# Two-ahead order of the heads in batches 1 to 3 of a decoder layer, with the q and k weights loaded by head

### What is the reference?

```python
k, v, r = mix(x, mk) @ Wk, mix(x, mv) @ Wv, sigmoid(mix(x, mr) @ Wr)
x1 = layernorm(x + (r * wkv(decay, first, k, v)) @ Wo)
sim = (ctx @ Wq.T) @ (ctx @ Wk.T).T / (sqrt(32) * 4)          # per batch
A = sigmoid(sim) * (sim >= kth_largest(sim, 153))
adj = (1 - g) * x1 + g * (A + A.T) / 2
x2 = layernorm(adj)                 # and once more ahead of q, k, v
q, k = rope(h @ wq + bq), rope(h @ wk + bk)                    # 16 heads of 128
p = softmax(causal(q @ k.T / sqrt(128)))
y = x2 + (p @ (h @ wv + bv)) @ wo + bo
out = layernorm(y + moe(layernorm(y)))   # top 2 of 4 experts, gelu
```

### What does the change do?

In batches 1 to 3 a group runs in four slots on every engine. In the slot of head n TensorE makes the scores of n, weights the values of n - 1, projects q and k of n + 2 (a part of k behind the transposes of n) and transposes the probabilities of n, in the order A, B, C of the banks. The last group has no further heads and puts parts of its output projection there. The values of a group come at its start. The q and k weights of groups 1 to 3 come in eight loads, one for each head and matrix. On VectorE the reciprocal of the mixer stands behind the rotation of the third head, and most of the striking out at the end of the group. Batch 0 keeps its order. The numbers of strikes and of halvings for each batch are those of before.

```diff
@@ -70,7 +70,7 @@
                 ("start", "keys", "scored0", "weighed1", "weighed2", "scored3", "again", "out"),
                 ("start", "keys", "scored0", "weighed1", "weighed2", "scored3", "again", "out"),
                 ("start", "keys", "scored0", "weighed0", "scored3", "again", "out"))[g]
-    return ("start", "weighed0", "weighed1", "weighed2", "weighed3", "out")
+    return ("values0", "slot1" if g > 0 else "slot0", "slot3", "out0", "out1", "out2")
 
 
 def rounds(b, g):
@@ -79,9 +79,8 @@
         return 0, (0,) * GH, (0,) * GH, 0
     if b == 0:
         return 1, (1, 1, 1, 0), (1, 1, 1, 2), 1
-    if g == 0:
-        return 0, (1, 1, 1, 0), (0, 1, 0, 1), 0
-    return 1, (1, 1, 1, 0), (1, 1, 1, 1), 1
+    return ((1, (1, 0, 0, 0), (0, 0, 0, 2), 0), (2, (1, 1, 0, 0), (0, 0, 0, 5), 0), (2, (1, 1, 0, 0), (0, 0, 0, 5), 0),
+            (2, (1, 1, 1, 1), (0, 0, 0, 4), 0))[g]
 
 
 def product_bank(j):
@@ -477,6 +477,14 @@
                     sp.wait_ge((s_h1, s_y, s_h1, s_y)[i], (16 * b + 8, 20 * b + 8, 16 * b + 12, 20 * b + 16)[i])
                 sp.dma_start(w2[:, SLOTS[i], :, :, :].bitcast(F32), w_d[st_, i]).then_inc(s_wld[SLOTS[i]], 16)
 
+            def load_heads(b, g, heads):
+                for hh in heads:
+                    cols = slice(hh * P, (hh + 1) * P)
+                    for a in range(2):
+                        sp.wait_ge(s_QK, 8 * (NG * b + g - 1) + 8 + 2 * hh + a + 1)
+                        sp.dma_start(w2[:, a, :, :, cols].bitcast(F32), w_d[g, 1 + a][:, :, :, cols]).then_inc(s_wqk_head[hh], 16)
             for b in range(B):
                 more = b + 1 < B
                 if b > 0:
@@ -488,11 +496,16 @@
                     for i in range(1, 4):
                         load_set(b, 0, i)
                 for g in range(1, NG):
+                    if b > 0:
+                        load_heads(b, g, (0, 1))
                     load_set(b, g, 0)
                     if b > 0 and g == 1:
                         store_out(b - 1)
-                    for i in range(1, 3):
-                        load_set(b, g, i)
+                    if b > 0:
+                        load_heads(b, g, (2, 3))
+                    else:
+                        for i in range(1, 3):
+                            load_set(b, g, i)
                     if more:
                         load_chain(4 * b + 4 + g)
                     load_set(b, g, 3)
...
+            def slots_of_group(b, g, more):
+                G = b * NG + g
+                if g == 0:
+                    sines(4 * G, 0)
+                    sines(4 * G, 1)
+                    sines(4 * G + 1, 0)
+                    sines(4 * G + 1, 1)
+                    root(("out", b - 1))
+                if more:
+                    ev_products(4 * b + 4 + g)
+                for hh in range(GH):
+                    m, n = 4 * g + hh, 4 * G + hh
+                    if hh > 0:
+                        if m + 1 < HEADS:
+                            sines(n + 1, 1)
+                        head_lo(n - 1, hh - 1)
+                    if m + 2 < HEADS:
+                        sines(n + 2, 0)
+                    if more and hh == 1:
+                        sum_products(4 * b + 4 + g)
+                if g < NG - 1:
+                    sines(4 * G + 5, 1)
+                head_lo(4 * G + 3, 3)
...
             def pt_out(n):
-                act.wait_ge(s_T, 3 * n + 1)
-                nc.scalar.copy(PT[2], ps[:, SC, 0:2 * P]).then_inc(s_PT, 1)
-                act.wait_ge(s_T, 3 * n + 2)
-                nc.scalar.copy(PT13, ps[:, SB, :]).then_inc(s_PT, 1)
-                act.wait_ge(s_T, 3 * n + 3)
-                nc.scalar.copy(PT[0], ps[:, SA, :]).then_inc(s_PT, 1)
+                for i, part in enumerate("CBA" if n < HEADS else "ABC"):
+                    act.wait_ge(s_T, 3 * n + i + 1)
+                    if part == "A":
+                        nc.scalar.copy(PT[0], ps[:, SA, :]).then_inc(s_PT, 1)
+                    elif part == "B":
+                        nc.scalar.copy(PT13, ps[:, SB, :]).then_inc(s_PT, 1)
+                    else:
+                        nc.scalar.copy(PT[2], ps[:, SC, 0:2 * P]).then_inc(s_PT, 1)
 
...
+            def slots_of_group(b, g, more):
+                G = b * NG + g
+                at = counts(b, g)
+                def values_out(t):
+                    act.wait_ge(s_V, 4 * G + 4 + t + 1)
+                    nc.scalar.copy(Vg[:, t, :], ps[:, PJ + t, :]).then_inc(s_Ve, 1)
+                if g == 0:
+                    for hh in range(2):
+                        swapped(G, g, hh, 0)
+                        if more and hh == 0:
+                            exponentials(4 * b + 4)
+                        swapped(G, g, hh, 1)
+                values_out(0)
+                if "values0" in at:
+                    count(b + 1)
+                values_out(1)
+                if more and g > 0:
+                    exponentials(4 * b + 4 + g)
+                values_out(2)
+                for hh in range(GH):
+                    m, n = 4 * g + hh, 4 * G + hh
+                    G2, g2, h2 = (G, g, hh + 2) if hh < 2 else (G + 1, g + 1, hh - 2)
+                    exps(n)
+                    if hh == 0:
+                        values_out(3)
+                    else:
+                        ot_out(n - 1, g, hh - 1)
+                    if f"slot{hh}" in at:
+                        count(b + 1)
+                    if m + 2 < HEADS:
+                        swapped(G2, g2, h2, 0)
+                    pt_out(n)
+                    if m + 2 < HEADS:
+                        swapped(G2, g2, h2, 1)
+                if "out0" in at:
+                    count(b + 1)
+                ot_out(4 * G + 3, g, 3)
+                if "out1" in at:
+                    count(b + 1)
+                if "out2" in at:
+                    count(b + 1)
 
...
+            def slots_of_group(b, g, more):
+                G = b * NG + g
+                at = counts(b, g)
+                def values_out(t):
+                    act.wait_ge(s_V, 4 * G + 4 + t + 1)
+                    nc.scalar.copy(Vg[:, t, :], ps[:, PJ + t, :]).then_inc(s_Ve, 1)
+                if g == 0:
+                    for hh in range(2):
+                        swapped(G, g, hh, 0)
+                        if more and hh == 0:
+                            exponentials(4 * b + 4)
+                        swapped(G, g, hh, 1)
+                values_out(0)
+                if "values0" in at:
+                    count(b + 1)
+                values_out(1)
+                if more and g > 0:
+                    exponentials(4 * b + 4 + g)
+                values_out(2)
+                for hh in range(GH):
+                    m, n = 4 * g + hh, 4 * G + hh
+                    G2, g2, h2 = (G, g, hh + 2) if hh < 2 else (G + 1, g + 1, hh - 2)
+                    exps(n)
+                    if hh == 0:
+                        values_out(3)
+                    else:
+                        ot_out(n - 1, g, hh - 1)
+                    if f"slot{hh}" in at:
+                        count(b + 1)
+                    if m + 2 < HEADS:
+                        swapped(G2, g2, h2, 0)
+                    pt_out(n)
+                    if m + 2 < HEADS:
+                        swapped(G2, g2, h2, 1)
+                if "out0" in at:
+                    count(b + 1)
+                ot_out(4 * G + 3, g, 3)
+                if "out1" in at:
+                    count(b + 1)
+                if "out2" in at:
+                    count(b + 1)
 
             act.wait_ge(s_omm, 1)
             context_out(0)
@@ -843,6 +930,9 @@
             for b in range(B):
                 more = b + 1 < B
                 for g in range(NG):
+                    if b > 0:
+                        slots_of_group(b, g, more)
+                        continue
                     G = b * NG + g
                     n0 = 4 * g + 4
                     at = counts(b, g)
@@ -1129,6 +1219,61 @@
                 for t in range(TC):
                     v.tensor_tensor(h[:, t, :], x2[:, t, :], bo[:, :], ALU.add)
 
+            def slots_of_group(b, g, more):
+                G, k = b * NG + g, b + 1
+                START, BEFORE, AFTER, _ = rounds(b, g)
+                at = counts(b, g)
+                if more:
+                    exponents(4 * k + g)
+                if g == 0:
+                    for hh in range(2):
+                        rotate(G, g, hh, 0)
+                        rotate(G, g, hh, 1)
+                    moments(h)
+                search(k, START)
+                if "values0" in at:
+                    decide(k)
+                for hh in range(GH):
+                    m, n = 4 * g + hh, 4 * G + hh
+                    G1, g1, h1 = (G, g, hh + 1) if hh < 3 else (G + 1, g + 1, 0)
+                    G2, g2, h2 = (G, g, hh + 2) if hh < 2 else (G + 1, g + 1, hh - 2)
+                    keys = hh > 0 and m + 1 < HEADS
```

(187 more changed lines are left out.)

### What did one profiled run look like?

The page is one execution under the profiler, slowest core; times in us unless marked ns, Lnnn a source line. Parts: engine busy times, 40 slices in busy tenths (PEclk is TensorE's granted clock), DMA queues, the critical chain, the costliest instruction groups (busy, mean ns, idle before and its releaser), DMA issues.

```text
span 1902.6 us, 22060 instructions
## 1 busy us (share of the span) xinstructions
PE 1777.0 (93%) x7392; PEld 1274.8 (67%) x7392; DVE 1331.6 (70%) x2654; ACT 976.2 (51%) x1958; POOL 691.4 (36%) x468
## 2 busy tenths in 40 slices
PE   8997988998989899999999999999999999999898
PEld 3433466676756676777767877777767877777576
DVE  6998887878776669878776598877865353434422
ACT  5656365656654446656644465665642344444322
POOL 3677433535563523323322233333312222222122
PEclk9997999999999999999999999999999999999899
DMA  7757534254374644233254533323343442332341
GB/s 294 282 204 281 211 146 171 81 194 165 118 297 149 236 174 160 101 149 138 101 221 155 215 111 149 133 106 149 150 160 133 177 155 89 133 133 89 133 148 51
DMA packets 38416, 306.68 MB, mean 161 GB/s; under 512 B 4624, under 2 KB 5008, under 8 KB 20640
## 3 DMA queue, kind: packets, MB, share of 16 engines
q1 hardware_dynamic: 35712, 286.36, 40.2%
q10 hardware_dynamic: 2592, 18.93, 2.8%
HBM read 230.82 MB, written 74.45 MB: 160 GB/s over the span
## 4 chain that ended last, share of the span: by engine, by line
PE 59%; DVE 17%; ACT 7%; DVEq 7%; POOL 5%; issue 3%; DMA 2%; ACTq 1%; POOLq 0%; SPq 0%
PE ps L1421 13%; PE ps L1423 12%; PE ps L1422 12%; PE ps L1466 7%; PE ps L1498 4%; POOL sh L557 3%; PE ps L1402 3%; DVEq L112 2%; PE ps L1413 2%; DVE qk L980 2%; DVE m L109 2%; PE ps L1564 2%; DVE PrPT L1004 2%; ACT signs L736 1%; DVE wkv L1094 1%
## 5 line engine op out<-in xcount | busy, mean ns | idle before, releaser
L1421 PE MATMUL ps<-xh,w 128*128 128x512 f32 x768 | 304.7, 397 | 5.9 <-ACT rc L888 2.7
L557 POOL TENSOR_TENSOR sh<-sh,rope 128x512 f32<-128x512 f32 x128 | 185.4, 1449 | 324.4 <-ACT sh L775 271.4
L1422 PE MATMUL ps<-xl,w 128*128 128x512 f32 x768 | 300.2, 391 | 0.0
L1423 PE MATMUL ps<-xh,w 128*128 128x512 f32 x768 | 300.0, 391 | 0.0
L784 ACT ACTIVATE PrPT<-ps,nmax 128x128 f32<-128x128 f32 (+3 forms) x256 | 132.6, 526 | 140.4 <-DVE nmax L996 139.5
L736 ACT ACTIVATE signs<-tk,cand,sgn 128x512 bf16<-128x512 f32 x186 | 150.4, 813 | 78.7 <-DVE cand L1035 62.3
L1466 PE MATMUL ps<-qk 128*128 128x128 f32 (+3 forms) x512 | 172.6, 457 | 19.3 <-DVE qk L980 19.3
L1421 PE MATMUL ps<-w,oh 128*128 128x512 f32 x448 | 183.7, 410 | 6.5 <-POOL ol L578 3.7
L573 POOL TENSOR_TENSOR ol<-of,oh 128x512 fp32r<-128x512 f32 x64 | 83.8, 1310 | 262.5 <-ACT oh L799 262.5
L1421 PEld LDWEIGHTS ps<-xh,w 128*128 128x128 f32 x768 | 144.5, 188 | 49.9 <-issue 9.8
L1423 PE MATMUL ps<-w,ol 128*128 128x512 f32 x448 | 175.0, 391 | 0.0
(11 more groups left out here) (197 smaller groups left out, 3643.9 us busy)
## 6 DMA issues: line engine op xcount, KB each, us to landing
w<-w_scratch SPq DMA_DIRECT2D x78, 2048.0 KB, 7.9
w_scratch<-w SPq DMA_DIRECT2D x18, 2048.0 KB, 10.5
ws<-in_wset SPq DMA_DIRECT2D x36, 512.0 KB, 5.9
kvr_scratch<-h SPq DMA_DIRECT2D x48, 256.0 KB, 6.5
w_scratch<-w ACTq DMA_DIRECT2D x6, 2048.0 KB, 12.1
wkv<-kvr_scratch SPq DMA_DIRECT2D x16, 768.0 KB, 5.2
qk<-in_wset ACTq DMA_DIRECT2D x10, 512.0 KB, 6.1
sim_scratch<-simst SPq DMA_DIRECT2D x4, 1024.0 KB, 9.3
```

Source lines behind the costliest of these rows:

```text
L557: tt(sh[:, a, :], sh[:, a, :], rope[:, 1, :], ALU.mult).then_inc(s_rs, 1)
L1421: mm(dst, ah, bh, start=start, stop=False, skip_group_check=True)
L1422: mm(dst, ah, bl, start=False, stop=False, skip_group_check=True)
L1423: ins = mm(dst, al, bh, start=False, stop=stop, skip_group_check=True)
```

### How long did it take before?

| | |
|---|---|
| median of three | 1913.01 us |
| profiled execution, its own time | 1904.6 us |
| its span | 1902.6 us |
| TensorE busy | 1777.0 us (93%) |
| VectorE busy | 1331.6 us (70%) |
| ScalarE busy | 976.2 us (51%) |
| GpSimd busy | 691.4 us (36%) |
| granted TensorE clock, mean | 0.983 |

### What was predicted before the run?

TensorE, nearly full, was taken to bound the kernel; 15 us won in batches 1 and 2 plus 2 us in batch 3 gave 1913 - 17 = 1896 us, taken as 1895 us, between 1882 and 1908.

### Faster or slower?

The edit hardly moved the run time (-0.43%).

The changed kernel took 1900.22 us in the median of 20 runs (1893.33 to 1906.77), the kernel before 1908.74 us (1902.04 to 1913.99): a ratio of 0.9957, 95% interval 0.9943 to 0.9971. That is 8.5 us less in the medians. The profiled executions have spans of 1902.6 us before and 1897.4 us after, 5.2 us apart.

The account below looks back on a forecast made before the run.

Parts of the forecast that it names:

- The waits for rotations and for evicted transposes should go, those for probabilities nearly.: TensorE's idle time ahead of a head's scores (0.81 us) and transposes (0.79 us): the first two vanish, probability waits nearly.
- The 2.5 us between a group of batches 1 and 2 and one of batch 3 is latency, as VectorE also strikes and halves.: Groups of four heads, 71.6 against 69.1 us: VectorE's work for the next batch makes rotation and softmax late for TensorE.
- Batches 1 and 2 win back 2.5 us in three groups each, 15 us.: Three groups in each of batches 1 and 2 win back the 2.5 us latency: 6 x 2.5 = 15 us.
- The last group of a batch gains nothing.: Last group has no heads to project, only shorter output-projection pieces as filler; nothing was counted for it.
- Batch 3 can win little, 2 us.: Batch 3's four groups win 0.5 us each, 2 us.
- The q and k weights come in time.: 512 KB loads by head: even at three times 7.9 us per byte, a group's loads fit in 70 us, some 30 us early.
- The strongest way to the other side: VectorE's and ScalarE's fixed orders delay heads; every group of three batches loses 1 us, 1925 us; chance of slower 0.12.

### Why was the prediction right, and where its steps were not?

The kernel became 8.5 us faster (1908.74 to 1900.22 us, ratio 0.9957), in the forecast direction and within the range of 1882 to 1908 us, but with half of the 17 us that were worked out. That 1900.22 us lies only 5 us from the 1895 us forecast is partly luck: the sum started from 1913.01 us, the median of three runs, where 20 runs of the same kernel have 1908.74 us.

**The main cause.** With q and k projected two heads ahead and the weighting of the values moved behind the next scores, TensorE projects where it had waited for ScalarE's eviction of the transposes and for rotated operands. In batch 3, where VectorE does nothing for a next batch, this takes 0.4 us off every head (11.77 to 11.37 us from scores to scores) and 5.9 us off the batch (397.0 to 391.1 us), of which an estimated 1.5 us is the clock. With the new order but VectorE's strikes and reciprocal where they had stood, batch 3 gained 4.2 us as well, with as much time at half clock as before; so there it is the order, and not the placing. In batches 1 and 2 the order pays only together with the new placing: with the strikes and the reciprocal put back the kernel took 1930.83 us, 26.5 us more than before, with 40.7 us of waits for normalised probabilities where the changed kernel has 12.6 us. The loads by head have no part in it: with them alone the time was 1904.07 us against 1904.32 us. Not shown is what the new placing would do in the old order.

**"The waits for rotations and for evicted transposes should go, those for probabilities nearly."** The first two went in batches 1 to 3, but for 1.9 us ahead of projections. Those for probabilities did not: 12.6 us in these batches against 9.7 us before. And 12.4 us of waits for the addition of a finished group came new, so that these waits together were 26.7 us before and 26.9 us after.

**"The 2.5 us between a group of batches 1 and 2 and one of batch 3 is latency, as VectorE also strikes and halves."** In part. Without the strikes the old order's groups took 70.15 us in place of 71.6 us, so the strikes are 1.5 us of it; what makes the other 1 us stays open.

**"Batches 1 and 2 win back 2.5 us in three groups each, 15 us."** This step failed, and it is the most mis-sized term. In the profiled executions batch 1 gained 3.2 us and batch 2 lost 1.2 us, 2.0 us together. The mechanism was right, but the sum let the 2.5 us vanish though VectorE kept all its work. Three of the four middle groups gained 1.6 to 2.5 us (71.6 to 69.1, 69.3 and 70.1 us), the fourth nothing, with a fall of the clock in it, since VectorE, with up to five strikes at the group's end, comes late to the addition of the output, for which TensorE then waits 1.2 to 2.4 us. Without these strikes the middle groups took 67.7 us against 70.15 us in the old order, 2.4 us less. In the first group the normalising of the previous batch's output, 4.8 us on VectorE, stands ahead of head 2's maxima, and TensorE waits 3.6 us. Moving it behind head 3 took that wait away, and the kernel to 1892.1 us (ratio 0.9920 to its kernel before at 1904.59 us), although part of the lateness came back at the group's end. By the medians that is 4 us less than the changed kernel, by the ratios 7 us.

**"The last group of a batch gains nothing."** It lost: with the moved projections set off it took 74.7 us in batches 1 and 2 where it had taken 71.6 and 72.2 us. TensorE waits 2.4 us for the addition at the group's start, the clock falls there for 3.4 us, and the pieces of the output projection are too short to cover the softmax of the group's third head, for which it waits 2.1 us. Without the strikes the first wait and the fall were gone, the last was 1.4 us, and the group took 69.8 us against 70.2 us: then the step holds. In batch 3 the loss is 0.3 us.

**"Batch 3 can win little, 2 us."** It won 5.9 us: 3.0 us in the stretch with the first group, 1.7 and 1.4 us in the middle groups (69.5 and 69.1 to 67.7 us), and -0.3 us in the last. I had taken 69.1 us as nearly the floor, though it still held the handover from the transposes to the weighting in every head. About 1.5 us of it is the clock, as the kernel before had half the clock in the first stretch for 6.8 us and the changed one for 3.4 us.

**"The q and k weights come in time."** Right: 7.0 us to landing, and no wait.

**The clock, which no step had.** The mean granted clock was 0.983 before and 0.976 after. At two levels, 1.0 and 0.5, that is 2 x 0.017 x 1902.6 = 65 us and 2 x 0.024 x 1897.4 = 91 us at half the clock. One fall of 3.4 us costs about 1.5 us: a group of batch 0, with unchanged code and the same waits, took 78.9 us with one and 77.4 us without. By these numbers the 26 us more cost an estimated 11 to 12 us in the profiled pair, as much as the gain that is missing there (17 - 5.2 us). By the same price, and with the time at half clock made equal, the estimate is a gain of 6.2, 6.3 and 4.4 us in batches 1, 2 and 3, 17 us in all. That this is the forecast sum is luck in part, as its parts are not the forecast ones: the middle groups gained less than 2.5 us, batch 3 more than 2 us, and the last groups of batches 1 and 2 lost. The clock's price also fits runs of one and the same kernel: of four runs of the changed kernel without strikes three took 1878.89 to 1879.96 us at a clock of 0.978 to 0.979, and one 1870.79 us at 0.983; by the price above 0.005 of clock is an estimated 8 us. The old order without strikes took 1885.94 us at 0.983, so that at a like clock the new order was worth about 15 us there, on single runs, where the medians give 8.3 us (1887.35 and 1879.08 us).

What the engine did ahead of a fall is seen in batch 2: idle for 2.2 us at a group's start, then 0.5 for 3.4 us; idle for 3.7 us in the first group, with 0.5 for 6.8 us from just before its end. The same idle time of 2.2 us at the start of batch 1's third group, at 846 to 848 us, had no fall behind it, so a gap makes a fall possible and not certain. The Trainium skill, "TensorE: Matmul & The Clock Gate", section "Part 1: The HAM clock gate", says that a gate sets the array's clock by how busy TensorE has lately been. By that rule few longer gaps can cost more than many short ones. The trace agrees: the old order's gaps of 0.5 to 0.8 us in the middle groups of batches 1 and 2 came with a clock of 1.00, and of the new order's eight gaps of over 2 us in the attention of these batches four came with a fall. By windows of 1 us these four falls are 17 of the 27 us more at half clock, an estimated 7.5 us. The other 10 us lie in code that the change left alone, most of it in batch 0 and in the experts; whether they are chance, single profiles do not show. In the profiled executions the kernels of the old order had 0.982 to 0.984, those of the new one with its placing 0.976 to 0.979.

**The strongest way to the other side** was that VectorE's fixed order makes heads late, 1925 us. That did not happen as built, but it is what the kernel with the old placing showed, 1930.83 us.

What stays open: with both causes of lateness taken out (no strikes, normalising behind head 3) the kernel took 1877.07 us, 10 us less than the old order without strikes by the medians and 15 us by the ratios. By the ends of TensorE's last matmuls the three batches were 2.4, 3.3 and 3.6 us shorter. The clock was still lower (0.979 against 0.984), and TensorE still waited 2 us for rotated operands in the first groups of batches 1 and 2. No run held the clock fixed, so every price of it here is an estimate.

### What carries over to other kernels?

Work that starts one step earlier on the bound engine moves the deadlines of all the others: list for each slot what the helper engine must finish before the bound engine's next step, and place bulk work behind those, as the difference of about 28 us between the two placings shows. When a reordering leaves out short gaps but gathers the rest in one long gap, count the clock with it. A stage in which there is nothing left to run ahead needs its own sum: here the last groups of two batches lost 2.5 and 3.1 us, about as much as the best middle group gained. And bound the stages by the engine that limits them: a helper that comes late moves its own marks, here by 2.1 us, and with them the gain from one stage into another.

### What did the runs show of the hardware?

VectorE's normalising from one SBUF buffer to another takes longer beside GpSimd. The four operations of 128x512 on h took 1.91 us together in batch 3, while GpSimd had nothing under way, and 4.76 us in batch 2, beside three tensor_tensor operations of 1.3 to 1.7 us on GpSimd. In batch 3, the timeline of VectorE:

```profile
1550.42 1.91 DVE L1036 TENSOR_SCALAR xn<-h,mv,rstd 128x512 f32<-128x512 f32 x4
```

And of GpSimd in batch 2, beside the 4.76 us:

```profile
1142.91 1.72 POOL L561 TENSOR_TENSOR wkv<-wkv,Nm 128x512 f32<-128x512 f32 x1
1144.77 1.26 POOL L563 TENSOR_TENSOR wkv<-wkv 128x512 f32<-128x512 f32 x1
1145.99 1.45 POOL L564 TENSOR_TENSOR wkv<-wkv 128x512 f32<-128x512 f32 x1
```

The Trainium skill, "SBUF — State Buffer", section "Who interferes with whom", has VectorE and GpSimd share a pair of ports that one instruction holds whole, so that the other waits; the trace agrees, as the four operations took 1.2 us each on average in place of 0.5 us. Soon behind it the two operations that normalise head 2's probabilities (128x384, at 1152.48) took 2.72 us, also beside GpSimd, where two such ones for head 1 took 0.82 us in batch 3. That the wait of 3.6 us stands in the first groups of batches 1 and 2 and not in that of batch 3 would fit: moving the normalising took the wait away, while GpSimd's part in it is argued from these times and not tested by a run.
